# Block 0 of four expert stages: its input from one-hot products on TensorE instead of a gather

**Profile.** One profiled execution on the slowest core, in us unless ns is written; L12 is line 12 of the kernel. 1 busy time (PEld: TensorE's weight loads), 2 busy tenths in 40 slices (PEclk: granted clock), 3 DMA queues, 4 the chain that ended last, 5 costly groups with the idle time before them and its releaser, 6 DMA issues.

```text
span 1111.0 us, 16023 instructions
## 1 busy us (share of the span) xinstructions
PE 909.4 (82%) x5562; PEld 698.3 (63%) x5562; DVE 561.8 (51%) x1560; ACT 257.0 (23%) x561; POOL 256.5 (23%) x259
## 2 busy tenths in 40 slices
PE   6816666879999699959979996798799769879993
PEld 5513333549999479925659985576499647646662
DVE  2679999743333522153442216472522247567764
ACT  0353222101111033312111112021111132224441
POOL 0000000022221144213024423000244100026872
PEclk9957787869999699975689996998899968879997
DMA  7380000345773748610327730402277300616852
GB/s 215 76 342 0 0 0 0 129 178 210 276 263 133 277 137 304 226 37 1 150 93 267 265 134 13 110 10 124 96 249 275 114 0 1 233 57 220 284 186 70
DMA packets 39104, 159.86 MB, mean 144 GB/s; under 512 B 13679, under 2 KB 18414, under 8 KB 29448
## 3 DMA queue, kind: packets, MB, share of 16 engines
q1 hardware_dynamic: 29096, 148.04, 38.1%
q0 software_dynamic: 9952, 11.13, 3.2%
HBM read 150.82 MB, written 18.64 MB: 153 GB/s over the span
## 4 chain that ended last, share of the span: by engine, by line
PE 65%; DVE 18%; DMA 5%; ACT 5%; issue 4%; SPq 1%; POOL 1%; DVEq 1%; POOLq 0%; ACTq 0%
PE PY L1156 14%; PE PH L1139 11%; PE PH L1144 7%; PE PH L411 4%; PE PH L1425 4%; DVE arena L689 3%; PE PH L625 2%; PE PY L1603 2%; DVE arena L704 2%; PE PH L1845 2%; DMA arena<-moe_outputs 2%; PE PY L1625 2%; DVE X L1095 2%; PE PH L1434 1%; ACT arena L1509 1%
## 5 line engine op out<-in xcount | busy, mean ns | idle before, releaser
L1156 PE MATMUL PY<-arena,hT 128*128 128x192 f32 x1050 | 195.4, 334 | 2.9 <-DVE hT L1455 2.6
L1156 PEld LDWEIGHTS PY<-arena,hT 128*128 128x128 f32 x1050 | 168.2, 190 | 24.1 <-issue 16.0
L1065 POOL DMA_INDIRECT moe_outputs<-out_rows,rows_of_blk x99 | 100.7, 1017 | 234.2 <-DVE out_rows L1173 173.5
L1139 PE MATMUL PH<-XGT,arena 128*128 128x128 f32 x1056 | 136.7, 280 | 9.1 <-DVE XGT L1131 4.0
L1139 PEld LDWEIGHTS PH<-XGT,arena 128*128 128x128 f32 x1056 | 126.8, 194 | 13.6 <-issue 11.4
L625 PE MATMUL PH<-arena,ident 128*128 128x296 f32 x192 | 82.8, 572 | 53.2 <-DVE arena L697 53.1
L1057 POOL DMA_INDIRECT XIN<-moe_inputs,rows_of_blk x99 | 101.2, 1022 | 94.5 <-DVE rows_of_blk L992 49.9
L461 POOL TENSOR_TENSOR rstd<-var_eps,minus_half 128x5 f32<-128x5 f32 x13 | 15.4, 1186 | 463.1 <-DVE var_eps L430 266.2
L625 PEld LDWEIGHTS PH<-arena,ident 128*128 128x128 f32 x192 | 44.5, 255 | 91.9 <-DVE arena L697 81.0
L411 PE MATMUL PH<-ones_b 128*128 128x512 bf16 x294 | 95.1, 474 | 0.6 <-ACT xT L501 0.6
L1173 DVE COPY out_rows<-PY 128x192 f32<-128x192 f32 x54 | 19.3, 357 | 142.9 <-PE PY L1156 142.9
(11 more groups left out here) (296 smaller groups left out, 1323.8 us busy)
## 6 DMA issues: line engine op xcount, KB each, us to landing
arena<-in_m_w SPq DMA_DIRECT2D x37, 1152.0 KB, 5.5
arena<-in_m_w SPq DMA_DIRECT2D x17, 1729.0 KB, 7.6
arena<-in_m_w SPq DMA_DIRECT2D x29, 771.0 KB, 4.7
arena<-in_m_w SPq DMA_DIRECT2D x17, 1251.0 KB, 8.2
arena<-bc_rows SPq DMA_DIRECT2D x4, 2368.0 KB, 16.7
arena<-moe_outputs SPq DMA_DIRECT2D x10, 480.0 KB, 4.0
arena<-in_patches SPq DMA_DIRECT2D x3, 640.0 KB, 6.5
moe_outputs<-zeros POOLq DMA_DIRECT2D x1, 1920.0 KB, 14.5
```

Of the source, the lines that this page charges most:

```text
L1065: p.indirect_dma_start(out=YD, out_offset=bass.IndirectOffsetOnAxis(rows_of_blk[:, b:b + 1], 0), in_=out_rows[:, s, :], in_offset=None, bo ...
L1139: pe.matmul(PH[:, banks[i], q * P:(q + 1) * P], up_weight(j, s, pair, i, q), XGT[:, s, 0, :], start=(q == 0), stop=False, skip_group_check ...
L1156: last = pe.matmul(PY[:, s % 2, 0:D], HID[:, s, m, :], down_weight(j, w, m), start=(m == 0), stop=(m == CHUNKS[j] - 1))
```

**Timings so far.**

| quantity | value |
|---|---|
| time, median of 3 runs | 1113.55 us (1110.06 to 1114.83) |
| the profiled execution: its own time / its span | 1112.83 us / 1111.0 us |
| mean granted TensorE clock | 0.86 |
| PE busy | 909.4 us, 82% of the span |
| DVE (VectorE) busy | 561.8 us, 51% |
| ACT (ScalarE) busy | 257.0 us, 23% |
| POOL (GpSimd) busy | 256.5 us, 23% |
| PE's share of the chain that ended last | 65% |
| keep_warm (L411) in that chain | 4% |

**Computes.**

```python
scores = xf @ gate_w.T + gate_b                      # 592 x 8
top_s, top_i = jax.lax.top_k(scores, 2)
gates = softmax(top_s)
comb = sum(one_hot(top_i, E) * gates[..., None], axis=1)
for j in range(E):                                   # every expert, its picked tokens alone count
    h = gelu(xf @ w_fc[j].T + b_fc[j])               # 192 -> 768
    out = out + comb[:, j:j+1] * (h @ w_proj[j].T + b_proj[j])
```

**Patch.** In stages 0 to 3 the input of block 0 comes from products on TensorE: for each token tile, the normed rows (stationary) times a one-hot of the token's rank in expert 0 (`ROW_SLOT`, made by VectorE right after the count, ahead of the slots). The rows come out transposed, with the upper 64 features in both halves, and ScalarE moves them to `XGT`. TensorE's order is then: these products, the fill, up 0, down 0, turn 1, turn 2, up 1, and on as before. GpSimd gathers from block 1 on. `WARM_FILL` is 0 in stages 0 to 3, `WARM_GATE` is 0 in stage 0. In stage 0 the gates' sums (`gate_sums_pe`, `gate_sums_v`) move ahead of the count.

```diff
-WARM_GATE = [8, 8, 8, 8, 8]
-WARM_FILL = [10, 10, 10, 10, 10]
+WARM_GATE = [0, 8, 8, 8, 8]
+WARM_FILL = [0, 0, 0, 0, 10]
+DIRECT = 1
+FETCHED = [DIRECT, DIRECT, DIRECT, DIRECT, NT]
...
@@ slots_v
+            if j == 0:
+                gate_sums_v(v)
             v.wait_ge(sem("counted"), j + 1)
             pg = PG[:, 0:16 * (NT + 1)].rearrange("p (t e) -> p t e", e=16)
+            if j < 4:
+                link(v, v.scalar_tensor_tensor(rank1[:], pg[:, 0:NT, 0:DIRECT], 1.0, MB[:, :, 0:DIRECT], ALU.add, ALU.mult))
+                for b in range(DIRECT):
+                    for t in range(NT):
+                        v.tensor_scalar(ROW_SLOT[:, b, t, :], iota[:], 1.0, rank1[:, t, b:b + 1], ALU.add, ALU.is_equal)\
+                            .then_inc(sem("row_slots"), 1)
...
+        def direct_pe(pe, j, n, src, b):
+            pe.wait_ge(sem("normed"), NT * (n + 1))
+            for t in range(NT):
+                pe.wait_ge(sem("row_slots"), (j * DIRECT + b) * NT + t + 1)
+                rows = slice(0, ROWS[t])
+                pe.matmul(PY[:, b, 0:P], src[rows, t, 0:P], ROW_SLOT[rows, b, t, :], start=(t == 0), stop=(t == NT - 1),
+                          skip_group_check=True)
+                last = pe.matmul(PY[:, b, P:2 * P], src[rows, t, D2:D], ROW_SLOT[rows, b, t, :], start=False,
+                                 stop=(t == NT - 1), skip_group_check=True)
+            last.then_inc(sem("rows_turned"), 1)
+
+        def direct_act(act, j, gain=None):
+            for b in range(DIRECT):
+                act.wait_ge(sem("rows_turned"), (b + 1) + FIRST[j])
+                if j == 0:
+                    weights_in(act, 0, b, b)
+                    gain = [col(0, b, 0), col(0, b, 1)]
+                for rows, c in ((slice(0, P), 0), (slice(0, D2), 1), (slice(D2, P), 1)):
+                    src = slice(D2 * c, P)
+                    last = act.activation(XGT[rows, b, c, :], PY[src, b, c * P:(c + 1) * P], ACT.Copy,
+                                          scale=1.0 if gain is None else gain[c][src])
+                last.then_inc(sem("input_ready"), 1)
...
@@ experts_pe (stages 1 to 3)
-            turn_block_pe(pe, j, 0, 0)
+            for b in range(DIRECT):
+                direct_pe(pe, j, n, src, b)
+            fill_pe(pe, j)
             up_block(pe, j, 0, 0)
+            down_block(pe, j, 0, 0, 2)
             turn_block_pe(pe, j, 1, 1)
-            for b in range(2):
-                step(b, b)
+            turn_block_pe(pe, j, 2, 2)
+            up_block(pe, j, 1, 1)
+            step(1, 1)
...
@@ moe0_pe
             gate_pe(pe, 0)
+            gate_sums_pe(pe)
             count_pe(pe, 0)
-            fill_pe(pe, 0)
-            gate_sums_pe(pe)
-            pe.wait_ge(sem("gate_sums_moved"), 1)
+            for b in range(DIRECT):
+                direct_pe(pe, 0, 2, XR, b)
...
-            turn_block_pe(pe, 0, 0, 0)
+            fill_pe(pe, 0)
             up(0, 0)
+            down_block(pe, 0, 0, 0, 2)
+            pe.wait_ge(sem("gate_sums_moved"), 1)
             turn_block_pe(pe, 0, 1, 1)
-            for b in range(2):
-                step(b, b)
+            turn_block_pe(pe, 0, 2, 2)
+            up(1, 1)
+            step(1, 1)
...
@@ moe0_v
             slots_v(v, 0)
-            gate_sums_v(v)
             weights_v(v, 0)
...
-            scaled_input(0, 0)
+            products(0, 0)
             for t in range(NT):
                 last = v.scalar_tensor_tensor(X[:, t, :], X2[:, t, :], TOPV[:, 1, t:t + 1], X[:, t, :], ALU.mult, ALU.add)
             link(v, last)
-            products(0, 0)
+            out_block(v, 0, 0, 0)
             scaled_input(1, 1)
-            for b in range(BUFS):
+            scaled_input(2, 2)
+            products(1, 1)
+            for b in range(1, BUFS):
                 step(b, b)
```

More of the change, by code:

```diff
@@ L146, in build @@
         low_part = sb("low_part", [P, NBLK[4]])
+        rank1 = sb("rank1", [P, NT, DIRECT])
         own_row = sb("own_row", [P, 1])
@@ L375, in build @@
         HID = hT.rearrange("p a n -> p (a n)")[:, 0:BUFS * NCH * P].rearrange("p (s m n) -> p s m n", s=BUFS, m=NCH)
+        ROW_SLOT = hT.rearrange("p a n -> p (a n)")[:, 2 * NCH * P:2 * NCH * P + DIRECT * NT * P]\
+            .rearrange("p (b t n) -> p b t n", b=DIRECT, t=NT)
         HG, d_ = view(d_, [BUFS, FH])
@@ L802, in gate_sums_pe @@
                 for k in range(2):
-                    last = pe.matmul(PY[:, 1, (j - 1) * 16:(j - 1) * 16 + E], ones[0:KD, :], GATES[j][0:KD, k, :],
+                    last = pe.matmul(PY[:, 2, (j - 1) * 16:(j - 1) * 16 + E], ones[0:KD, :], GATES[j][0:KD, k, :],
                                      start=(k == 0), stop=(k == 1), skip_group_check=True)
@@ L811, in gate_sums_v @@
                 E = EXPERTS[j]
-                last = v.tensor_copy(GS[:, j - 1, 0:E], PY[:, 1, (j - 1) * 16:(j - 1) * 16 + E])
+                last = v.tensor_copy(GS[:, j - 1, 0:E], PY[:, 2, (j - 1) * 16:(j - 1) * 16 + E])
             last.then_inc(sem("gate_sums_moved"), 1)
@@ L904, in wslot, with in_buffer @@
             return load_no(j, b) % WSLOTS[j] if isinstance(b, int) else (s - (NT - 1 if j == 4 else 0)) % WSLOTS[j]
-        def gathered(j, s):
-            return [b for b in range(FIXED_ROWS[j], NBLK[j]) if b % BUFS == s]
+        def in_buffer(name, j, s):
+            return [b for b in range((FETCHED if name == "rows_in" else FIXED_ROWS)[j], NBLK[j]) if b % BUFS == s]
         def arrived(eng, name, j, b, s):
-            base = sum(16 * len(gathered(i, s)) for i in range(j))
-            base -= 16 * len([q for q in range(FIXED_ROWS[j]) if q % BUFS == s])
+            base = sum(16 * len(in_buffer(name, i, s)) for i in range(j))
+            base -= 16 * len([q for q in range(NBLK[j]) if q % BUFS == s and q < in_buffer(name, j, s)[0]])
             if isinstance(b, int):
@@ L1044, in experts_sp @@
             for s in range(BUFS):
-                arrived(sp, "y_stored", j, gathered(j, s)[-1], s)
+                arrived(sp, "y_stored", j, in_buffer("y_stored", j, s)[-1], s)
             for r in range(COPIES[j]):
@@ L1050, in experts_pool @@
         def experts_pool(p, j, rstd_of=None):
-            nb, first = NBLK[j], FIXED_ROWS[j]
+            nb, first = NBLK[j], FETCHED[j]
             def gather(b):
@@ L1086, in experts_pool @@
                     rstd_of(b + 2, (b + 2) % BUFS)
-                if b >= first:
+                if b >= FIXED_ROWS[j]:
                     scatter(b)
@@ L1184, in up_block, with experts_pe @@
             up_pair(pe, j, s, 0, [2 * (s % 2), 2 * (s % 2) + 1], [sem(f"m{j}_up")] * 2, free)
-        def experts_pe(pe, j):
+        def experts_pe(pe, j, n, src):
             nb = NBLK[j]
@@ L1229, in step @@
                 out_block(v, j, b, s)
-            for b in range(2):
+            out_block(v, j, 0, 0)
+            for b in range(1, 3):
                 block_input(v, j, b, b, gain)
-            for b in range(BUFS):
+            for b in range(1, BUFS):
                 step(b, b)
@@ L1279, in moe0_act @@
             turn_act(act, 1)
+            direct_act(act, 0)
             gate_act(act, 0)
@@ L1346, in moe1_pe @@
             count_pe(pe, 1)
-            fill_pe(pe, 1)
-            experts_pe(pe, 1)
+            experts_pe(pe, 1, 3, XN)
         def moe1_act(act):
             turn_act(act, 2)
+            direct_act(act, 1)
             gate_act(act, 1)
@@ L1378, in moe2_pe @@
             count_pe(pe, 2)
-            fill_pe(pe, 2)
-            experts_pe(pe, 2)
+            experts_pe(pe, 2, 5, XR)
         def moe2_act(act):
             turn_act(act, 4)
+            direct_act(act, 2, [ln_w1x[:, 0:1], ln_w1x[:, 1:2]])
             gate_act(act, 2)
@@ L1401, in moe3_pe @@
             count_pe(pe, 3)
-            fill_pe(pe, 3)
-            experts_pe(pe, 3)
+            experts_pe(pe, 3, 10, XN)
         def moe3_act(act):
             turn_act(act, 7)
+            direct_act(act, 3)
             gate_act(act, 3)
```

**After the run.** Faster: a run takes 1.5% less time than it did.

| | before | changed | ratio, 95% interval |
|---|---|---|---|
| first comparison, median (4 runs each) | 1113.35 us (1110.06 to 1114.83) | 1096.29 us (1093.59 to 1099.10) | 0.9851 (0.9816 to 0.9886) |
| the changed kernel timed again (11 and 6 runs) | 1112.74 us (1101.99 to 1115.40) | 1095.79 us (1094.61 to 1098.82) | 0.9872 (0.9826 to 0.9917) |
| the first profiled execution, its time / span | 1112.83 / 1111.0 us | 1094.93 / 1093.1 us | |

The kernel became faster by 14 to 17 us by the two ratios, and by 9 to 20 us over their intervals.

A forecast was written before the change was run, and what follows sets the result against it. TensorE was taken to bound the block loops at unchanged pace, with gains at the stage heads. Stages 0 to 3 gave 9 + 0 + 2 + 2 = 13 us, so 1113.55 - 13 = 1100.5; predicted 1101 us, 8 in 10 between 1095 and 1109.

The forecast's parts named there:

- 9 us to stage 0: Head of stage 0: up 0 follows the fill at once and down 0 is done before up 1, 9 us gained.
- up 0 20.1 us after those output products: Stage 0: up 0 was to start near 231.5 instead of 240.22, 8.7 us earlier.
- 1.2 us more for the new rank and one-hots on VectorE: Before the fill of stage 0: the new rank and five one-hots delay the fill by about 1.2 us.
- about 1 us back for the gate warming dropped: Before the fill of stage 0: dropping the gate warming gives about 1 us back.
- up 1, forecast 31.1 us after the output products: Stage 0: up 1 near 242.5 instead of 249.89, with down 0 already done, worth another 2.15 us.
- Stage 1 was forecast at zero: Head of stage 1: up 0 3.9 us earlier, taken back by the low clock and the one-row order; gain about 0.
- the price of putting up 0, the function, down 0, the turn and up 1 in one row: Block 0's function no longer hides behind up 1: about 2 us in stage 1 with its table load, 1 us in the others.
- 1.5 us on up 0 for the low clock: Stage 1 without warming after the fill: up 0 runs partly at the low clock, about 1.5 us more.
- The forecast's other side: Stages 0 to 3: clock stays 0.50 through up 0, down 0, up 1; some 4 us each, 1117 us; no separate chance.
- Stages 2 and 3 gained about 2 us each: Stages 2 and 3: each was to gain about 2 us.
- the forecast had 13: Sum over stages 0 to 3: 9 + 0 + 2 + 2 = 13 us gained.

**Why the prediction of 1101 us held, and which steps missed.**

The measured medians are 1096.3 and 1095.8 us, against 1113.4 and 1112.7 of the kernel before. They lie inside 1095 to 1109, but near its lower end. Point by point:

**The main cause is stage 0, as predicted.** The forecast gave 9 us to stage 0, because its up products of block 0 (up 0) follow the fill at once, where 4.27 us of warming and 1.89 us of gate sums stood between, and because block 0's down products (down 0) are done before up 1 starts. The four traces that carry all of that change have stage 0 at 146.1 to 147.3 us, the three without any of it at 153.8 to 155.7: 8.5 us between the means (146.4 and 155.0). With stage 0 changed alone the kernel took 1100.95 us against 1110.58, ratio 0.9944 (0.9910 to 0.9979). With stages 1 to 3 changed alone the ratio was 0.9994 (0.9947 to 1.0040). The traces split the start of up 0 in part. It came 28.8 us after the first mixer's output products in the kernel before, 26.3 us with only the gate sums moved into the place of the gate warming, where it then waited for the gather (3.09 us in that chain), and 21.5 us with the whole change. So 2.6 us are the sums; the other 4.7 are the gather and the warming after the fill, which no run takes apart.

**How stage 0 gets there missed in two sizes that cancel.** The forecast had up 0 20.1 us after those output products: 1.2 us more for the new rank and one-hots on VectorE, and about 1 us back for the gate warming dropped. Up 0 came at 21.5. The rank and the one-hots took their 1.2 us (225.97 to 227.16), but the 1 us did not come. The gate sums that moved into that place ran at the low clock, 3.44 us instead of 1.89, as long as the warming (3.40), and their copies took another 0.41 us of VectorE ahead of the rank. The direct products on TensorE, for which the forecast had no term, took 4.6 us (226.60 to 231.21); here they cost nothing, since VectorE's one-hots for the fill lasted until 232.23. On the other side, up 0 came at full clock, 4.9 us for its two pairs (232.51 to 237.37) instead of 7.5 (240.22 to 247.74). So up 1, forecast 31.1 us after the output products, came 31.3 us after them. That it did is in part luck. In the second trace of the changed kernel the first twelve products of up 0 took 2.90 us instead of 1.58, behind the same direct products, and up 1 came at 32.5; with only the gate sums moved they took 1.58 without any direct products. What sets the clock there is not shown.

**Stage 1 was forecast at zero and lost 2.3 us.** The step that failed is the price of putting up 0, the function, down 0, the turn and up 1 in one row. The forecast put about 2 us on the function with its table load, 1.5 us on up 0 for the low clock (measured: 3.99 us instead of 2.45, right), and nothing on down 0 beyond the 2.15 us that it took before. TensorE waited 3.1 us for the table load and the function, the clock behind this wait was 0.51, and down 0 took 3.87 us (3.66 and 4.19 in the two other traces with this stage changed and nothing added). With 12 matmuls that nobody reads put into this wait, down 0 took 2.20 us and stage 1 went from about 112.9 to 111.6. The three traces with the change alone have 112.8 to 113.9 us there, the four without it 110.3 to 111.4. The forecast's other side (the low clock through up 0, down 0 and up 1 in every stage, 1117 us in all) thus came about in parts. Down 0 had it in these three traces of stage 1, with up 0 in two of them and with up 1 in the third. In stage 3 up 0 had it in all four traces with the change (2.17 to 2.81 us for its first twelve products instead of 1.58), in stage 2 in two of four (2.90).

**Stages 2 and 3 gained about 2 us each, as forecast.** Counted from behind the unedited work at their start, stage 2 took 113.7 to 114.0 us in the four traces without the change and 110.4 to 112.6 in the four with it, stage 3 127.0 and 124.4 to 126.0. The means differ by 2.2 and 1.9 us. In stage 2 the gain was 1.1 us in the two traces with up 0 at the low clock and 3.2 in the two others, so 2 us is the mean of two cases there.

**The sum.** 8.5 - 2.3 + 2.2 + 1.9 = 10.3 us are seen in the changed stretches; the forecast had 13. The difference in the times was 17 us in either pair of medians, 14 to 17 by the ratios. The interval of the later comparison (0.9826 to 0.9917, that is 9 to 19 us) holds 10.3, that of the first (0.9816 to 0.9886, 13 to 20 us) does not, so the cause of the rest, some 4 to 6 us by the ratios, stays open. The kernel before scatters by more than that: in the two later series 10 of 25 and 4 of 11 of its runs took less than 1107 us, while in the first comparison all four took 1110 to 1115, which makes that difference large.

In the first pair of traces 8.3 us lay in attention and in stage 4, which no edit touched. Such stretches move without an edit to them: with stage 0 changed alone the attention ahead of stage 4 took 64.75 us, with 12 matmuls added in stage 1 of the changed kernel 72.30, and the kernel before, run again, moved by 2.1 us in the attention ahead of stage 3. Stage 4 goes with the attention ahead of it: 144.8 to 144.9 us in the four traces where that took 64.8 to 65.9, and 146.6 to 146.8 where it took 69.5 to 72.3. Whether a kernel that is shorter ahead of these stretches meets a better moment of the clock more often was not tried and stays open: of the five traces with the change in any stage four had the short attention there, of the three without it none.

**What to carry to other kernels.**

A chain of small steps in front of a loop is worth a look of its own: here a gather for the first block, the warming beside it, sums that only later stages need and down products that waited for the next block's up products came to 8.5 us in one stage. When work is reordered so that TensorE waits where it used to be busy, price what follows the wait at both clocks: behind 3.1 us of waiting in stage 1 the down products took 3.87 us, behind 1.3 us in stage 0 2.19. And split two traces by stretch before a difference is believed: stretches with no edit can hold as much of it as the change.

**What the runs showed of the hardware.**

The same attention code took 64.8 to 72.3 us in eight traces. Where it was short, its closing projection ran at 3.53 us for twenty instructions, where long at 5.20: the granted clock was 0.92 in 898 to 935.5 of the first trace of the changed kernel and 0.84 in 910 to 952 of that of the kernel before. "TensorE: Matmul & The Clock Gate" of the Trainium skill, section "Part 1: The HAM clock gate", says that the window in which activity is watched runs freely and does not start with the kernel, so that the count of slow matmuls varies from run to run. These traces agree on the second half: in two executions of the changed kernel the first twelve up products of stage 0 took 1.58 and 2.90 us, at granted clocks of 1.00 (232.5 to 234) and 0.50 (232 to 234). The window itself no run here shows. One pair of traces tells little for small stretches here: the kernel before alone spread from 1100.80 to 1116.16 us in 25 runs.

An fp32 product of 128x128x128 shows as two instructions in these traces, 0.43 us for both at the low clock (direct products of stage 0) and 0.22 at the full one (those of stage 1, started at 375.89, 376.11, 376.33). In stage 1 of the changed kernel the granted clock was 0.51 in the work behind a wait of TensorE of 3.1 us (390 to 392); with 12 matmuls in that wait it was 1.00 in the same stretch.
